# A language-model tower on one core: the remainders of the split B rows stay in PSUM, and rows are numbered by partition first

### Which function is being tuned?

```python
# scan layer i (twice), x of shape (B=2, L=1024, D=128), N=16 states
Bm = h_in @ W_B[i] + b_B[i];  Cm = h_in @ W_C[i] + b_C[i]
dt = softplus(h_in @ W_dt[i] + b_dt[i])
a = exp(dt[..., None] * A);   u = (dt * h_in)[..., None] * Bm[:, :, None, :]
h = scan(h[t] = a[t] * h[t-1] + u[t])                  # for each of D x N
y = einsum('bln,bldn->bld', Cm, h) + D_skip[i] * h_in  # then gelu, W_mix, layernorm, residual

# experts: E=8, K=2, cap=640
logits = xf @ Wr + br;  topk_p, topk_i = top_k(softmax(logits), K)
slot = expert * cap + position_in_expert               # dropped when position >= cap
expert_in[slot] = xf[tok]
out = gelu(expert_in @ W1 + b1) @ W2 + b2
y[tok] += out[slot] * w_norm                            # x is added at the end
```

### What does the change do?

The remainder of the split is written back into the PSUM bank that holds B and C, so the buffer `rest` goes. Since the next phase's dt product overwrites that bank, PE now waits for the finished split (`split_ready`) ahead of it, and the preparation up to `second_rest` stands one state earlier on each engine. In the expert stage rows of `x_rows` and of `y_tok` are numbered with the partition as the outer index, so that a partition reads consecutive rows of DRAM; POOL's `iota` that numbers the tokens follows. The loads of the second choice's results are issued by ACT instead of SP.

```diff
--- before.py
+++ after.py
@@ -130,8 +130,7 @@
         hT = [sb(f"hT{i}", [P, T]) for i in range(2)]
         dt = sb("dt", [P, 2, L])
         du = sb("du", [P, 2, L])
-        bc = sb("bc", [P, L])
-        rest = sb("rest", [96, ET * D])
+        bc = sb("bc", [P, ET * D])
         part = sb("part", [96, ET * D], BF16)
         split = [sb(f"split{i}", [96, ET * D], BF16) for i in range(2)]
         a_ring = sb("a_ring", [P, GU, L])
@@ -299,11 +298,11 @@
 
         Y_LAG = 3
         PE_POST = (7, 7, 10, 10)
-        PE_PREP = (18, 19, 22, 23)
+        PE_PREP = (17, 17, 22, 23)
         ACT_POST = (4, 6, 8)
-        ACT_PREP = (12, 13, 15)
+        ACT_PREP = (11, 12, 15)
         DVE_POST = (7, 8)
-        DVE_PREP = (11, 12, 14)
+        DVE_PREP = (10, 11, 14)
         PE_ROUTER = (21, 31, 31)
         ACT_ROUTER = (14, 14)
         DVE_ROUTER = (12, 12)
@@ -314,6 +313,14 @@
 
 
         PARTS = ((0, ST // 2), (ST // 2, ST))
+        y_v = y_tok.rearrange("(k p j) d -> p k j d", p=P, k=TOPK)
+
+        def load_choice(engine, k):
+
+            engine.wait_ge(rows_out, 16 * ST * NE)
+            for g in (0, NG - 1, *range(1, NG - 1)):
+                js = slice(TPG * g, TPG * (g + 1))
+                engine.dma_start(picked[k][:, js, :], y_v[:, k, js, :]).then_inc(got[g], 16)
 
         def part_psum(a):
             return bank(6 + a)[:, 0:(PARTS[a][1] - PARTS[a][0]) * D].rearrange("p (t d) -> p t d", d=D)
@@ -380,8 +387,7 @@
                                  bc_dram[p, is_c, :, u % NS:u % NS + 1, :].rearrange("h n l -> n h l")
                                  .broadcast_to([P, NSPLIT, HALF])).then_inc(row_in[i % NS], 16)
 
-            rows_v = x_rows.rearrange("(e t p) c -> p e t c", p=P, e=NE)
-            y_v = y_tok.rearrange("(k j p) d -> p k j d", p=P, k=TOPK)
+            rows_v = x_rows.rearrange("(e p t) c -> p e t c", p=P, e=NE)
 
             def load_weights(e, i):
                 sp.dma_start(w1b[i], W1[:, e, :]).then_inc(w_in[i], 16)
@@ -404,11 +410,7 @@
                     load_rows(e + i + 2, i)
                     sp.wait_ge(out_psum, 2 * e + 2 * (i + 1))
                     load_weights(e + i + 2, i)
-            sp.wait_ge(rows_out, 16 * ST * NE)
-            for g in (0, NG - 1, *range(1, NG - 1)):
-                js = slice(TPG * g, TPG * (g + 1))
-                for k in range(TOPK):
-                    sp.dma_start(picked[k][:, js, :], y_v[:, k, js, :]).then_inc(got[g], 16)
+            load_choice(sp, 0)
             for g in range(NG):
                 if g < NG - 1:
                     sp.wait_ge(out_ready, TPG * (g + 1))
@@ -479,7 +481,7 @@
                     h_times_c(u)
 
             pool.wait_ge(g_ready, H_RING + NS * NPH)
-            v.iota(z2[:, :, D], [[P, NT]], -FAR, 1, allow_small_or_imprecise_dtypes=True).then_inc(origin_ready, 1)
+            v.iota(z2[:, :, D], [[1, NT]], -FAR, NT, allow_small_or_imprecise_dtypes=True).then_inc(origin_ready, 1)
             pool.wait_ge(origin_ready, 1)
             pool.wait_ge(zeroed, 16 * 2)
             pool.sem_inc(outputs_free, 2)
@@ -592,8 +594,8 @@
 
             def second_part(p):
                 act.wait_ge(split_first, p + 1)
-                v.activation(part[64:96, 0:HALF], rest[64:96, 0:HALF], ACT.Copy).then_inc(split_second, 1)
-                v.activation(split[p % 2][32:64, 0:HALF], rest[32:64, 0:HALF], ACT.Copy).then_inc(split_ready, 1)
+                v.activation(part[64:96, 0:HALF], bc_banks(p)[64:96, :], ACT.Copy).then_inc(split_second, 1)
+                v.activation(split[p % 2][32:64, 0:HALF], bc_banks(p)[32:64, :], ACT.Copy).then_inc(split_ready, 1)
 
             def copy_dt(p):
                 act.wait_ge(dt_ready, p + 1)
@@ -689,6 +691,7 @@
                                      bank(2 * (f % 2), 2).rearrange("p (a b) -> p a b", a=2)[:, :, 0:CAP // 2],
                                      ACT.Gelu, bias=b1_sb[:, 2 * k + i, f:f + 1]).then_inc(hid_ready, 1)
 
+            load_choice(act, 1)
             act.wait_ge(got[NG - 1], 16 * TOPK)
             for k in range(TOPK):
                 for j in range(TPG * (NG - 1), NT):
@@ -719,7 +722,7 @@
             own.link(v.memset(sel[:, :, :], 0.0))
             v.memset(not_first[:, :, 0:1], 0.0).then_inc(filled, 1)
 
-            bias, first, left, second = bc[0:96, 0:ET * D], split[1][:, 0:ET * D], rest[:, 0:ET * D], part[:, 0:ET * D]
+            bias, first, left, second = bc[0:96, 0:ET * D], split[1][:, 0:ET * D], a_ring[0:96, 0, 0:ET * D], part[:, 0:ET * D]
             dve.wait_ge(biases_in, 16 * 3)
             own.link(v.tensor_copy(first, bias))
             own.link(v.tensor_tensor(left, bias, first, ALU.subtract))
@@ -831,12 +834,12 @@
 
             def first_rest(p):
                 dve.wait_ge(bc_ready, 2 * (p + 1))
-                v.scalar_tensor_tensor(rest[:, 0:HALF], bc_banks(p)[0:96, :], bbc[0:96, p // NSEQ:p // NSEQ + 1],
+                v.scalar_tensor_tensor(bc_banks(p)[0:96, :], bc_banks(p)[0:96, :], bbc[0:96, p // NSEQ:p // NSEQ + 1],
                                        split[p % 2][:, 0:HALF], ALU.add, ALU.subtract).then_inc(split_first, 1)
 
             def second_rest(p):
                 dve.wait_ge(split_second, p + 1)
-                v.tensor_tensor(split[p % 2][64:96, 0:HALF], rest[64:96, 0:HALF], part[64:96, 0:HALF], ALU.subtract)\
+                v.tensor_tensor(split[p % 2][64:96, 0:HALF], bc_banks(p)[64:96, :], part[64:96, 0:HALF], ALU.subtract)\
                     .then_inc(split_ready, 1)
 
             def normed(p, h=None):
@@ -1114,7 +1117,7 @@
             def project_dt(p, h):
                 if p > 0 and h == 0:
                     pe.wait_ge(bc_ready, 2 * (p + 1))
-                    pe.wait_ge(split_first, p + 1)
+                    pe.wait_ge(split_ready, 2 * (p + 1))
                 half = mm(halves(dt_banks(p))[h], wdt[:, p // NSEQ, :], halves(h_in(p))[h])
                 if h == 1:
                     half.then_inc(dt_psum, 1)
```

### Where does the old version spend its time?

One profiled execution on the slowest core, in us unless ns is written; L12 is line 12 of the kernel. 1 busy time (PEld: TensorE's weight loads), 2 busy tenths in 40 slices (PEclk: granted clock), 3 DMA queues, 4 the chain that ended last, 5 costly groups with the idle time before them and its releaser, 6 DMA issues.

```text
span 473.0 us, 4060 instructions
## 1 busy us (share of the span) xinstructions
PE 314.4 (66%) x1120; PEld 169.9 (36%) x1120; DVE 332.3 (70%) x568; ACT 185.3 (39%) x240; POOL 319.7 (68%) x212
## 2 busy tenths in 40 slices
PE   0299542885569875898657967884401999999800
PEld 0155220332223322333222424342400688778700
DVE  6578849999999999999999999577630122222125
ACT  1024575347157482484824832044200323333202
POOL 6769606999499993999949998327774045554522
PEclk9999875899699997899988998789555799999975
DMA  4503659946988059970799500021112133433034
GB/s 98 102 12 141 265 145 319 348 175 186 315 296 187 4 160 300 353 175 0 179 357 306 147 0 0 0 89 46 51 36 74 28 98 106 139 96 96 22 110 157
DMA packets 44536, 67.65 MB, mean 143 GB/s; under 512 B 7730, under 2 KB 17515, under 8 KB 44262
## 3 DMA queue, kind: packets, MB, share of 16 engines
q1 hardware_dynamic: 41702, 62.87, 43.1%
q0 software_dynamic: 2816, 4.57, 3.5%
HBM read 57.59 MB, written 11.08 MB: 145 GB/s over the span
## 4 chain that ended last, share of the span: by engine, by line
PE 31%; DVE 30%; issue 16%; ACT 9%; DMA 7%; POOL 5%; SPq 1%; DVEq 0%; POOLq 0%; ACTq 0%; PEldq 0%
PE ps L1057 30%; DVE h_ring L970 11%; DVE ps L957 5%; DMA big<-in_W 3%; ACT a_ring L652 3%; POOL x_rows L490 2%; DVE split L839 2%; DVE tok L792 1%; DVE h_ring L1044 1%; DMA a_ring<-y_tok 1%; DVE du L943 1%; DVE ps L941 1%; POOL g_ring L471 1%; ACT dt L600 1%; ACT work L613 1%
## 5 line engine op out<-in xcount | busy, mean ns | idle before, releaser
L471 POOL TENSOR_TENSOR g_ring<-h_ring,big 128x1024 f32<-128x1024 f32 x64 | 149.2, 2349 | 32.1 <-DVE h_ring L970 25.8
L1057 PE MATMUL ps<-g_ring,ident 128*128 128x512 f32 x256 | 132.2, 652 | 0.0
L970 DVE TENSOR_TENSOR_SCAN h_ring<-a_ring,ps 128x1024 f32<-128x1024 f32 x40 | 91.0, 2282 | 7.7 <-issue 6.9
L1057 PE MATMUL ps<-big 128*128 128x128 f32 (+1 forms) x448 | 76.2, 329 | 3.5 <-DMA big<-in_W 1.0
L1057 PE MATMUL ps<-split,sel 96*128 96x512 bf16 x112 | 37.9, 400 | 61.0 <-DVE h_ring L970 57.3
L502 POOL DMA_INDIRECT y_tok<-big,dest_i x40 | 38.9, 971 | 54.1 <-DVE big L1027 43.4
L1057 PEld LDWEIGHTS ps<-g_ring,ident 128*128 128x128 f32 x256 | 53.3, 209 | 56.5 <-issue 49.4
L463 POOL TENSOR_TENSOR a_ring<-du,big 128x1024 f32<-128x1024 f32 x24 | 56.4, 2351 | 22.7 <-DVE du L943 15.9
L1057 PEld LDWEIGHTS ps<-big 128*128 128x128 f32 x448 | 60.2, 195 | 16.9 <-issue 6.0
L970 DVE TENSOR_TENSOR_SCAN h_ring<-ps,a_ring 128x1024 f32<-128x1024 f32 x24 | 54.6, 2274 | 1.4 <-ACT ps L649 1.3
L688 ACT ACTIVATE big<-ps,b_sb 128x640 f32<-128x640 f32 x32 | 25.4, 794 | 75.3 <-PE ps L1057 75.3
(11 more groups left out here) (161 smaller groups left out, 357.5 us busy)
## 6 DMA issues: line engine op xcount, KB each, us to landing
big<-bc_dram SPq DMA_DIRECT2D x88, 512.0 KB, 11.2
big<-in_W SPq DMA_DIRECT2D x16, 256.0 KB, 3.1
x_rows<-big SPq DMA_DIRECT2D x1, 2600.0 KB, 9.5
big<-x_rows SPq DMA_DIRECT2D x8, 325.0 KB, 3.3
y_tok<-big SPq DMA_DIRECT2D x1, 2048.0 KB, 14.0
a_ring<-y_tok SPq DMA_DIRECT2D x8, 256.0 KB, 4.9
out<-h_ring SPq DMA_DIRECT2D x4, 256.0 KB, 2.5
y_tok<-big,dest_i POOLq DMA_INDIRECT x40
```

The costliest lines, as they stand in the source:

```text
L471: v.tensor_tensor(g_ring[:, u % GU, :], h_ring[:, u % GU, :], row_slot(u, 1), ALU.mult)\
L970: v.tensor_tensor_scan(h_ring[:, n % GU, :], decay, added, 0.0, ALU.mult, ALU.add)\
L1057: return v.matmul(out_ap, lhsT, rhs, start=start, stop=stop)
```

### What were the times without the change?

| what | value |
|---|---|
| time, median of 3 runs (lowest to highest) | 475.92 us (472.61 to 501.78) |
| the profiled execution: its time, its span | 474.78 us, 473.0 us |
| busy PE, DVE, ACT, POOL | 314.4, 332.3, 185.3, 319.7 us |
| DVE and POOL busy from 133.0 to 191.3 us (phase 1) | 57.11 and 50.84 of 58.3 us |
| DVE and POOL busy from 191.3 to 249.6 us (phase 2) | 57.12 and 50.95 of 58.3 us |
| expert stage until the last matrix product | about 362 to 449 us |
| from the last load of results on | 455.0 to 473.0 us |

### What did the forecast say?

DVE was taken to bound the scan phases (busy 57.1 of 58.3 us in phases 1 and 2). Gains of about 13.5 (subtraction) + 0.7 (first row load) + 2.5 (result loads) = 17 us gave 458.5 us, range 453 to 467.

### What happened to the run time?

The kernel now needs 3.4% less time.

The changed kernel takes 458.04 us (median of 4 runs) against 474.39 us for the kernel before (4 runs); the ratio is 0.966 with a 95% interval of 0.961 to 0.971. One disturbed execution of each (685.65 and 501.78 us) is counted in the medians and left out of the ratio. The profiled execution after took 458.21 us, its span is 456.5 us (before 473.0 us): 16.5 us less. POOL and ACT did exactly the work of before (319.7 and 185.3 us busy); DVE's busy time fell from 332.3 to 317.1 us.

What follows compares the result with a forecast made beforehand.

Steps and rivals of the forecast that it cites:

- The step that I rested most on: Scan phases: the split's second subtraction, reading PSUM, takes 0.7 us each time, removing 14.7 us from DVE, on the path.
- The preparation one state earlier should stall nobody: Scan phases: the earlier preparation is needed for the PSUM bank and should stall nobody; no size given.
- 13 to 14 us, for phase 0 is close to POOL's own pace: Scan phases: of the 14.7 us removed from DVE, 13 to 14 us are gained, phase 0 being near POOL's pace.
- The result loads should end 2 to 3 us sooner: Expert stage: result loads on the chain end 2 to 3 us sooner through packets four times as long and a second queue.
- The first load of rows may lose 0.7 us: Expert stage: the first load of rows, 3.06 us on the chain, may lose about 0.7 us with longer packets.
- the failed term: Expert stage: result loads ending 2 to 3 us sooner, counted as 2.5 us in the sum.
- The danger that I named: Expert stage: 40 scatters to addresses 8 KB apart each grow 1 us; half showing loses 20 us, about 479 us.

### Why was the prediction right, and which of its terms was not?

The time came out as forecast (458.5 us forecast, 458.04 us measured; a gain of 17 us forecast, 16.4 us measured). The step that I rested most on was right; one term was nothing, and that the sum came so close is in part luck.

**The main cause.** The second subtraction of the split, 32x512 elements on DVE, took 4.5, 4.5 and 7.8 us in the kernel before, because with both inputs in SBUF it did not run until POOL's queued multiplications were done. With the remainder in PSUM it takes 0.689 us in every phase. That is 14.8 us of DVE, which bounds the scan phases (57.1 of 58.3 us busy before, 53.4 of 54.6 us after), and the traces are 14.8 us apart at the end of the last phase. That the memory of the operand makes the subtraction fast, and not its place in the program, is shown by four kernels; that the kernel keeps the gain takes the place as well:

| second subtraction, kernel time | preparation placed as before | preparation one state earlier |
|---|---|---|
| remainder in SBUF | 4.5 to 7.8 us, 473.6 us (kernel before) | 5.7 to 9.0 us, 483.6 us |
| remainder in PSUM | 0.69 us, 474.0 us | 0.69 us, 458.0 us (kernel after) |

That POOL is what it waits for is read from the traces: in the three kernels with the remainder in SBUF all nine slow subtractions end 0.54 to 0.55 us after POOL's unbroken run, and ahead of the scans, with POOL idle, the same instruction took 0.68 us. No run took POOL's work away.

The Trainium skill, page "SBUF — State Buffer", section "Who interferes with whom", states that a DVE instruction with two SBUF inputs contends with a GpSimd instruction that reads SBUF, and one with at most one SBUF input, outside some modes, does not. This case agrees on both: 0.69 us with one input in SBUF, up to 9.0 us with two. The Trainium skill, same page, section "SBUF: two separate sides", says that whoever starts first holds the port pair shared by DVE and GpSimd for the whole instruction and the other blocks. In the scans that is not the whole price: with the remainder back in SBUF and the placement early (483.6 us), DVE waited in phase 0 through the rest of one POOL instruction of 2.33 us and three more that followed without a gap, 8.95 us in all. The measurement decides: the price there is the length of POOL's unbroken backlog.

**"The preparation one state earlier should stall nobody"** held, but the sentence hid half of the change. Neither part gains alone: the remainder in PSUM with the old placement took 474.0 us, the placement alone 483.6 us. Holding the remainder in the bank makes PE wait for the finished split ahead of the dt product; in the old placement PE stands there for 4.8 us per phase, with POOL and DVE waiting for what lies behind it in PE's order (DVE 6.1 us in phase 1), and all 16 us are given back. In the earlier placement PE's wait is 1.3 us and DVE waits 0.2 us for PE. The wait is not shown to be the whole price of the late place: with the old placement and the dt products moved behind the next spreading of B, PE's wait was 0.2 us, yet the kernel took 467.9 us, with DVE waiting 2.5 us for PE and 0.6 us for a late step size in each phase. I had called the placement needed for the bank and had not priced what it would cost to leave it out.

**"13 to 14 us, for phase 0 is close to POOL's own pace"** was a little too careful. Phase 0 gained its full 7 us: the scans behind the step size start at 125.71 us for 132.84 us. The ground was right all the same: POOL's waits in that part of phase 0 shrank from 7.5 us to 0.25 us, so its slack was just enough.

**"The result loads should end 2 to 3 us sooner"** is the step that failed: they gained nothing. From the issue of the first load to DVE's second group of operations of the last sum it is 8.14 us before (455.03 to 463.17 us) and 8.14 us after (438.50 to 446.64 us), with packets four times as long and two queues. I had taken the count of packets for the limit. The second queue gave nothing either. The DMA queues of the last stretch of the kernel before (packets, MB, time of the packets as a share of 16 engines over 28 us):

```profile
q1 hardware_dynamic: 4800, 3.15, 35.1%
```

And of the kernel after (over 28.5 to 29 us):

```profile
q1 hardware_dynamic: 1152, 2.10, 22.3%
...
q10 hardware_dynamic: 576, 1.05, 11.1%
```

The packets fell from 4800 to 1728, and their time went from 9.8 us (35.1% of 28) to 9.5 to 9.7 us (33.4% of 28.5 to 29) of all 16 engines: it follows the bytes, 3.15 MB both times, the final stores included. With the numbering, the order and the queue of before the kernel took 457.6 us, and with the new numbering on one queue 457.3 us, so neither part hid a gain of the other. The Trainium skill, page "DMA: Bandwidth & Descriptors", section "Issuing engines are not separate DMA queues", says that issuing from several engines saves only issue time. The runs agree: 457.3 us with one queue, 458.0 us with two.

**"The first load of rows may lose 0.7 us"**: it lost 0.2 us (2.85 for 3.06 us). In all traces it takes 2.67 to 2.92 us with the new numbering and 3.04 to 3.12 us with the old.

**What stood in for the failed term** was not forecast: PE's stretch behind the scan phases took 17.6 us instead of 18.9 us at a granted clock of 0.81 instead of 0.75, 1.3 us, and the first expert 0.3 us. So 14.8 + 0.2 + 1.3 + 0.3 is about 16.5 us, where the forecast was 13.5 + 0.7 + 2.5. Two errors, the careful phase 0 and the loads, nearly cancelled against each other and against the clock. That is luck. What sets the clock of that stretch was not tested; it is not the numbering, for with the old numbering and the split as changed its first 14 products took 7.45 us as well.

**The danger that I named**, results scattered to addresses 8 KB apart growing by 1 us each, did not occur: the 40 scatters took 38.9 us of POOL before and after.

### What carries over to other kernels?

An instruction whose longest run is ten times its shortest, at one shape, may be waiting inside: compare where it ends with where the other engine's unbroken run ends before looking at its size, and if they match, try one of its two inputs in PSUM. When a buffer moves into a bank that someone else wants, look at what an in-order engine will hold behind the new wait, and place the release ahead of it; the two edits here are worth 16 us together; apart, one is worth nothing and the other costs 10 us. Before counting on longer packets, see whether the time of the packets follows their number or their bytes.

### What did the runs show of the hardware that was not expected?

The wait of DVE behind POOL outlasts POOL's single instructions when these follow each other without a gap. With the remainder back in SBUF and the placement early, 0.69 us of work took 8.95 us, to 0.55 us after the end of POOL's run; in that run each multiplication's record starts about 0.03 us before the one ahead of it ends. At the end of the kernel, where the contention is left in place, POOL pauses between two instructions, and DVE gets in. The timeline of the last sum, kernel after:

```profile
443.57 1.14 DVE L1047 SCALAR_TENSOR_TENSOR h_ring<-a_ring,wk,tok 128x128 f32<-128x128 f32 x4 [10.50 <-DMA a_ring<-y_tok]
...
446.35 1.26 POOL L510 TENSOR_TENSOR h_ring<-tok,a_ring 128x512 f32<-128x512 f32 x1 [8.98 <-ACT a_ring L698]
446.64 2.99 DVE L1047 SCALAR_TENSOR_TENSOR h_ring<-a_ring,wk,tok 128x128 f32<-128x128 f32 x4 [0.75 <-DMA a_ring<-y_tok]
447.70 1.26 POOL L512 TENSOR_TENSOR h_ring<-h_ring,a_ring 128x512 f32<-128x512 f32 x1
```

The same four operations of DVE, both inputs in SBUF, take 1.14 us while POOL is idle and 2.99 us when POOL's two additions (446.35 to 448.96 us) lie in their way. The first of the four alone:

```profile
446.64 1.12 DVE L1047 SCALAR_TENSOR_TENSOR h_ring<-a_ring,wk,tok 128x128 f32<-128x128 f32 x1 [0.75 <-DMA a_ring<-y_tok]
```

It ends at 447.77 us, 0.15 us after POOL's first addition (447.62 us), and does not wait for the second, which starts 0.08 us after the first has ended. The second of the four runs into that one and ends 0.15 us after it. So here each wait is for one POOL instruction; the trace of the kernel before shows the same (464.34 us behind 464.19 us). Whether the pause of 0.08 us is what lets DVE in was not tested. An estimate from the two lengths: up to 2.99 - 1.14 = 1.9 us on the path may be had there; it was not tried.

A stall of DVE was followed by a lower clock of PE. With the early placement alone in the kernel before, the subtraction left PE idle for 6.36 us; the granted clock was 0.51 in the next 5.5 us, the 1.2 GHz level, and sums that take 1.88 us took 3.62 us; DVE then waited 2.1 us for PE in each phase. In the unchanged kernel before, PE was slow as well behind its idle 4.4 us (0.56 from 177.1 to 184.8 us), but DVE had by then all it needed from PE.
